# Order inside an image round: fifth exponential, low part of the attention input, residual sum

**Profile.** How to read it: one execution, slowest core, us unless ns; L and a number is a source line. 1 busy time by engine, 2 the same in 40 slices (tenths; PEclk the granted TensorE clock), 3 DMA queues, 4 the chain that set the end, 5 groups by cost and what they waited for, 6 DMA issues and landing times.

```text
span 1045.9 us, 24890 instructions
## 1 busy us (share of the span) xinstructions
PE 905.5 (87%) x7815; PEld 664.7 (64%) x7816; DVE 712.8 (68%) x1842; ACT 527.6 (50%) x1107; POOL 538.5 (51%) x647
## 2 busy tenths in 40 slices
PE   6889988888888888888754389999999999999994
PEld 5666644554555455554323278888888888888883
DVE  6896768888888888788878635454555545555462
ACT  3577766777767677677664533232232322323220
POOL 7411112666656666656673126565565655556543
PEclk9988989999999999999985589999999999999998
DMA  9000212333333333333354134443434424434430
GB/s 260 3 2 12 72 42 73 89 107 94 97 84 97 93 103 97 98 103 103 114 150 63 18 67 68 70 75 68 75 61 70 74 49 73 70 72 74 71 53 4
DMA packets 118308, 80.26 MB, mean 77 GB/s; under 512 B 64576, under 2 KB 110944, under 8 KB 118112
## 3 DMA queue, kind: packets, MB, share of 16 engines
q1 hardware_dynamic: 96656, 53.88, 19.0%
q0 software_dynamic: 20240, 24.77, 14.9%
q10 hardware_dynamic: 1344, 0.74, 0.3%
HBM read 35.00 MB, written 22.84 MB: 55 GB/s over the span
## 4 chain that ended last, share of the span: by engine, by line
PE 54%; DVE 29%; issue 8%; ACT 3%; POOL 2%; DMA 1%; DVEq 1%; SPq 1%; POOLq 0%; ACTq 0%
PE acc L2318 20%; PE big L2308 12%; DVE work L1424 7%; PE big L1970 3%; PE acc L2029 3%; DVE work L1729 2%; PE py L1931 2%; DVE work L1308 2%; PE py L1962 2%; DVE work L1731 2%; DVE work L1364 2%; PE px L1918 1%; PE px L1892 1%; PE py L2059 1%; DVE work L1445 1%
## 5 line engine op out<-in xcount | busy, mean ns | idle before, releaser
L1215 ACT ACTIVATE work<-big,work 128x256 f32<-128x256 f32 x312 | 122.1, 476 | 288.2 <-DVE work L1731 273.5
L2308 PE MATMUL big<-work,expert_w 128*128 128x256 f16 x1872 | 213.3, 275 | 13.2 <-DMA work<-work 12.7
L2318 PE MATMUL acc<-expert_w,work 128*128 x1872 | 213.0, 274 | 12.1 <-DVE work L1731 10.4
L2318 PEld LDWEIGHTS acc<-expert_w,work 128*128 128x128 f16 x1872 | 180.4, 98 | 44.3 <-issue 22.2
L2308 PEld LDWEIGHTS big<-work,expert_w 128*128 x1872 | 184.4, 99 | 36.0 <-issue 13.6
L1424 DVE TENSOR_REDUCE work<-big 128x4 f32<-128x1024 f32 x128 | 155.5, 1215 | 48.3 <-PE big L1970 48.1
L792 POOL DMA_INDIRECT out<-work,sidx x78 | 144.0, 1847 | 48.5 <-POOL sidx L789 33.6
L1751 DVE SCALAR_TENSOR_TENSOR work<-acc,work 128x256 f32<-128x256 f32 x78 | 34.2, 479 | 183.0 <-PE acc L2318 183.0
L1970 PE MATMUL big<-work 64*128 64x256 f16 x1024 | 98.7, 277 | 34.5 <-DVE work L1424 19.8
L783 POOL DMA_INDIRECT work<-m_rows,gidx x78 | 78.7, 1009 | 45.0 <-POOL gidx L780 33.1
L1731 DVE TENSOR_TENSOR work<-work 128x1024 bf16<-128x1024 f32 x78 | 95.6, 1226 | 2.7
(11 more groups left out here) (350 smaller groups left out, 1542.3 us busy)
## 6 DMA issues: line engine op xcount, KB each, us to landing
work<-in_L_ffn_W SPq DMA_DIRECT2D x64, 256.0 KB, 3.0
work<-expert_w SPq DMA_DIRECT2D x96, 128.0 KB, 2.1
out<-expert_w SPq DMA_DIRECT2D x16, 256.0 KB, 2.2
out<-expert_w POOLq DMA_DIRECT2D x16, 256.0 KB, 5.6
m_rows<-work SPq DMA_DIRECT2D x16, 256.0 KB, 2.7
expert_w<-in_x SPq DMA_DIRECT2D x3, 1024.0 KB, 16.4
work<-m_rows,gidx POOLq DMA_INDIRECT x78, 2.8
work<-work SPq DMA_TRANSPOSE x78
```

Of the source, the lines that this page charges most:

```text
L1215: last = s.activation(hf[:, f, :], big[:, half, k * TT:(k + 1) * TT], ACT.Gelu_apprx_tanh, bias=b1e[:, bass.ds(e * FC + f, 1)], scale=1.0 ...
L2308: last = t_.matmul(dst, w[:, bass.ds(e * (NC * F) + (c * F + f * P), P)], x[:, c, :], start=(n == 0 and c == 0), stop=(n == 2 and c == NC ...
L2318: last = t_.matmul(acc[:, 2 * t, :], x[:, f, t * P:(t + 1) * P], w[:, bass.ds(e * (FC * D) + f * D, D)], start=(f == 0 and n == 0), stop=( ...
```

**Starting point.**

| what | value |
|---|---|
| time, median of 3 runs | 1050.67 us (1041.09 to 1055.63) |
| the profiled execution's own time, and its span | 1047.63 us, 1045.9 us |
| TensorE busy (matmul) | 905.5 us, 87% of the span |
| VectorE busy | 712.8 us, 68% |
| ScalarE busy | 527.6 us, 50% |
| GpSimd busy | 538.5 us, 51% |
| 300 to 350 us, two image rounds or nearly: TensorE, VectorE, ScalarE, GpSimd busy | 44.40, 42.41, 36.26, 32.44 of 50.00 us |
| 600 to 1046 us, the experts: the same | 419.88, 222.23, 123.42, 241.31 of 446 us |

**Reference program.**

```python
h = tok(x)                                    # three Haar levels, weighted bands, inverse
h = h + splat_attention(layernorm(h))         # 16 centres
y = layernorm(h)                              # the block's input, one image = 256 rows
a = layernorm(y) * ln1_g + ln1_b
q, k, v = a @ Wq, a @ Wk, a @ Wv              # 16 heads of 16
p = softmax(q @ k.T / 4)                      # 256 x 256 for each head
x4 = y + (p @ v) @ Wo
m = layernorm(x4) * ln2_g + ln2_b
gates, idx = top2(softmax(m @ Wg))            # 8 experts
out = h + x4 + sum over 2 chosen experts of gelu(m @ W1 + b1) @ W2 + b2, by gates
```

**Patch.** Three steps change their place, each inside one engine's list for a round. ScalarE does the exponential of group 4 ahead of the normalized rows of image i+4. GpSimd makes the low part of the attention input of image i+2 between the multiplication and the addition of the expert rows. VectorE does the residual sum of image i-1 ahead of maximum 4, and the front statistics of image i+5 behind the residual's statistics. No operation is added or removed.

```diff
@@ GpSimd, expert_inputs(i, n) @@
             pool_c.link(g.tensor_tensor(m, m, g2b[:].unsqueeze(1).broadcast_to([P, NS, D]), ALU.mult))
-            g.tensor_tensor(m, m, b2b[:].unsqueeze(1).broadcast_to([P, NS, D]), ALU.add).then_inc(m_ready.sem, 1)
             if is_image(n):
                 input_low(n)
+            g.tensor_tensor(m, m, b2b[:].unsqueeze(1).broadcast_to([P, NS, D]), ALU.add).then_inc(m_ready.sem, 1)
             m_ready.wait(pool, i, 1)
@@ ScalarE, image_round(i) @@
                 turned_input(n2)
+            if is_image(i):
+                probabilities(i, 4)
             if is_image(n4):
                 front_tokens(n4)
-            if is_image(i):
-                probabilities(i, 4)
             if is_image(n2):
                 k_high(n2)
@@ VectorE, image_round(i) @@
                 maximum_parts(n1, 0)
-            if is_image(n5):
-                front_stats(n5)
+            if is_image(c1):
+                residual(c1)
             if is_image(n1):
                 maximum(n1, 4)
             if is_image(c1):
-                residual(c1)
                 residual_stats(c1)
+            if is_image(n5):
+                front_stats(n5)
             if is_image(n2):
                 k_low(n2)
```

**After the run.** Faster: a run takes 1.4% less time than it did.

| | before | after |
|---|---|---|
| median of 4 runs each, compared with one another | 1048.26 us | 1033.88 us |
| lowest to highest | 1041.09 to 1055.63 us | 1029.52 to 1038.93 us |
| span of the profiled execution | 1045.9 us | 1036.0 us |

The ratio of the times is 0.9855, with a 95% interval of 0.9806 to 0.9903: about 14 us less, between 10 and 20 by the interval.

What follows compares the result with a forecast made beforehand. No engine alone bounds the rounds of about 26.7 us; a chain of waits alternates between VectorE and TensorE. Query projection 1.0 us earlier, 0.85 kept, in 12 rounds: 10 us less, so 1041 us, range 1030 to 1051.

Steps and rivals of the forecast that it cites:

- these three releases: Before the query projection: residual sum ends near 331.6 instead of 334.06, fifth exponential 332.0 instead of 332.88, low part 332.2 instead of 333.35.
- Size of the step: On TensorE, in the round around 332 us: query projection at about 333.1 instead of 334.12, 1.0 us earlier.
- What ScalarE takes back: ScalarE still does the front rows ahead of the key copy, which takes a little back, leaving 0.85 us a round.
- VectorE's limit: VectorE's work reordered without a gap: maximum 5 still begins near 335.97, ends near 337.2, before group 6's first scores at 338.8.
- The sum: All three moves act in some 12 image rounds, 0.85 us each: 10 us; the expert stage, over 400 us, untouched.
- The way to the other side: Residual sum ahead of maximum 4: output projection 0.5 us late each round, maximum and scores slip, nothing gained, about 1058 us.

**Why the prediction came true, and where its terms were off.**

The main cause: three releases in a row, on three engines, held the query projection on TensorE (ScalarE's fifth exponential, GpSimd's low part of the attention input, VectorE's residual sum), and the change makes all three earlier at once. The projection starts 5.22 us after maximum 3, from which each round is read here, instead of 6.54, and a round at the full granted clock takes 25.31 us instead of 26.64. With the steps of any one engine put back, most of it is gone: the round at the full clock took 26.23 us with the exponential put back, 26.38 with the low part put back, 26.7 with VectorE's order put back and 26.39 with VectorE's order as the only change. Those kernels took 1050.78, 1043.54, 1047.76 and 1049.01 us, against 1049.42 for the kernel before beside them, each with a 95% interval of the ratio that includes 1; with all three moves the kernel took 1033.88 us.

The prediction named these three releases and said that the query projection would start earlier by them; that held. Point by point:

- **Size of the step.** It put the query projection 1.0 us earlier, and it came 1.32 us earlier. It let the low key products begin behind the second scores of group 5, at 332.5 us or 4.9 after maximum 3 (they came at 4.8), and gave them the 0.6 us of their row. In fact the low part set their start, 0.06 us behind its end (380.15 to 380.21), and the query projection began 0.45 us after them (380.66), while their row lasts 0.61 us: the rows of these two groups of matmuls overlap.
- **What ScalarE takes back.** It took off 0.15 us a round for the front rows, now ahead of the key copy. That did not show: the first scores of group 6 came 1.32 us earlier, as much as the projection, and maximum 6 1.33.
- **VectorE's limit.** Maximum 5 was to stay where it was. It did (8.47 us after maximum 3, 8.39 before), and the limit left the gain whole, as forecast. What it did not say is that this uses the limit up: the idle 1.41 us ahead of maximum 6 is gone, and VectorE reaches maximum 6 at the same moment as the first scores that it needs, to within 0.1 us.
- **The sum.** 0.85 us in 12 rounds made 10 us; 14.4 us were measured (10 to 20 by the interval), inside the range. The term that was too small is the gain of a round. The 12 rounds were right: in that many the query projection starts 5.22 or 5.23 us after maximum 3, in nine of them 1.30 to 1.32 us earlier than before and in three 0.92 to 1.08, together some 15 us. The prediction reckoned with one length of a round, 26.7 us, which is that at the full clock; four of the nine rounds before took 28.2 at 0.94. In the two profiled executions the clock hid part of the gain: the changed kernel had two rounds of nine at the full clock and the kernel before five, so the nine together gained 6.9 us and not 11.9. Whether the change itself lowers the clock is not shown: the mean granted clock was 0.931 to 0.946 in the four runs of the changed kernel and 0.930 to 0.951 in 47 of the kernel before.
- **The way to the other side.** The residual sum, now ahead of maximum 4, might have waited for the output projection, of which the margin was some 0.4 us. In the nine full rounds it did not wait: it followed the maximum's parts at once. In two rounds near the start and the end it did, for 1.23 us (at 167.47) and 0.91 us (at 482.41), where the kernel before had no such wait. In the first of them the query projection still started at 5.22 us after maximum 3. In the second it started at 6.39, no earlier than before, but behind the low part and not behind the sum.
- **Which move of VectorE's matters.** The prediction let the sum begin where the front statistics had begun, so it took two moves as one. The one that suffices is the front statistics' way out. With the sum left behind maximum 4 the kernel took 1036.80 us (ratio 0.985): the sum then ends at 5.09 us after maximum 3, still in time. With the sum early and the statistics left in place it took 1040.03 us (0.991): the sum was in time as well, but maximum 4 came too late for the first scores of group 5, which waited 0.53 us for it.

**What to carry to other kernels.**

Where one instruction waits for several releases in a row, list when each ends, and move all that end after the time you want: moving the latest alone brings you only to the next, which here was 0.25 us a round out of 1.3, too little for ten runs of the kernel to show. A step needs to be early only up to the moment at which the others are done; the residual sum, which ends 3.95 us after maximum 3, had over a microsecond to spare. And when an idle gap of the engine behind has closed, as VectorE's 1.41 us here, moving the same releases further gives nothing unless that engine's own sequence becomes shorter too; this last was read from the rows and not tried.

**What the runs showed of the hardware.**

Some small VectorE steps stretch to the end of a GpSimd operation that runs beside them. The step at line 1376 (of the front statistics) on 128 x 2 elements has a median of 0.20 us in the changed kernel and of 1.04 us in the one with the front statistics left ahead of maximum 4, where it fell beside the addition of the expert rows, ending at 353.02 us as the addition ended at 352.99. A subtraction of 128 x 16 elements (line 1434) takes 0.18 us in one half of the round and 1.19 us beside GpSimd's multiplication in the other, before and after the change. Not every small step does so: the two at line 1367 took 0.25 us beside the addition of the expert rows (at 331.62 in the kernel before) and 0.25 us with GpSimd idle (at 396.57 in the changed one). The Trainium skill, "SBUF — State Buffer", section "Who interferes with whom", says that VectorE in a two-port mode, or with two inputs in SBUF while GpSimd reads SBUF, contends with GpSimd for a shared port pair, and that the one that issues second is blocked until the other is done; these traces agree, with the 1.04 and 1.19 us.

TensorE's granted clock, as a mean over a round, is 1.00 in some and 0.94 in others of the same kernel, at the same work: a round at 0.94 is 1.2 to 1.6 us longer. The 0.94 is a mean: in the kernel before, the clock was 1.00 from 336 to 340 us, with TensorE busy all the time, and 0.64 from 344 to 348 us, part of which then ran at the lower of the two levels, 1.2 instead of 2.4 GHz. There the 12 matmuls at line 1962 took 2.62 us (at 344.55), and 1.48 us at the full clock (at 372.33). Such a stretch costs a round as much as the whole change is worth in it, so rounds were compared at the same granted clock.
